# First edge stage of a four-layer graph network: scalar normalisation, sigmoid ends and the product with y0 on ScalarE, the running maximum as one scan

## The edit

Four parts, all in the first edge stage (`l == 0`); the other stages only index `kc` one slot further.

- The 8 normalising instructions of the scalar columns move from VectorE to ScalarE (8 activations with scale 1/std and bias -mu/std; VectorE makes the bias).
- The products of both tensor-product inputs with y0 (one 125x640 instruction each on VectorE) become 4 activations each on ScalarE, and so does the copy of the scalar columns.
- 0.5 * tanh + 0.5 moves from two VectorE instructions to three on ScalarE, right behind the tanh.
- The four steps of the running maximum become one `tensor_tensor_scan` over 4 heads x 5 slots, the first slot of each head carrying in the old maximum.

ScalarE's list is reordered with it: `norm_and_messages` is split into `norm_rows_t` (before the exponential) and `messages_in` (behind it).

```diff
                 def tp_inputs(src, y, dst, c, done):
...
-                    ve.tensor_copy(dst[:, :, C_S:C_S + CS], src[:, :, 96:F])
-                    c.step(ve.tensor_tensor(dst[:, :, C_YV:C_YV + F], src[:, :, 0:F],
-                                            bc(y[:, :, 0:1], (EP, T, F)), ALU.mult))
+                    if l:
+                        ve.tensor_copy(dst[:, :, C_S:C_S + CS], src[:, :, 96:F])
+                        last = ve.tensor_tensor(dst[:, :, C_YV:C_YV + F], src[:, :, 0:F],
+                                                bc(y[:, :, 0:1], (EP, T, F)), ALU.mult)
+                    c.step(last)
...
                 def norm_rows(tr):
-                    for i in range(2 * T):
-                        src = (GS, GD)[i // T][b]
-                        o = XN[:, i % T, 192 + CS * (i // T):192 + CS * (i // T) + CS]
-                        ve.tensor_scalar(o, src[:, i % T, 0:CS], lst[:, i, 0:1], lrs[:, i, 0:1],
-                                         ALU.subtract, ALU.mult)
+                    ve.scalar_tensor_tensor(lnb[:, :], lst[:, :, 0], -1.0, lrs[:, :, 0], op0=ALU.mult, op1=ALU.mult)\
+                      .then_inc(S["nb_done"], 1)
...
                 def first_outputs(tr):
+                    ve.tensor_copy(al[:, :, 0], mx[1 - b][:, :, T])
+                    ve.tensor_copy(mk[:, :, :], bc(kc[tr.q][:, :, 1].unsqueeze(1), (EP, H, T + 1)))
...
-                    for t in range(T):
-                        prev = mx[b][:, H * (t - 1):H * t] if t else mx[1 - b][:, H * (T - 1):]
-                        c.step(ve.scalar_tensor_tensor(mx[b][:, H * t:H * t + H], prev, kc[tr.q][:, t, 1:2],
-                                                       al[:, H * t:H * t + H], op0=ALU.add, op1=ALU.max))
+                    c.step(ve.tensor_tensor_scan(mx[b][:, :, :].rearrange("p h t -> p (h t)"),
+                                                 mk[:, :, :].rearrange("p h t -> p (h t)"),
+                                                 al[:, :, :].rearrange("p h t -> p (h t)"), 0.0, ALU.add, ALU.max))
...
-                    ve.wait_ge(S["tanh_done"], cnt(ph, "tanh_done", tr))
-                    ve.tensor_scalar(MG2[:, :, 96:F], SG[:, :, 0:CS], 0.5, 0.5, ALU.mult, ALU.add)
-                    c.step(ve.tensor_scalar(SG2[:, :, :], SG[:, :, CS:96], 0.5, 0.5, ALU.mult, ALU.add))
+                    ve.wait_ge(S["sg_done"], cnt(ph, "sg_done", tr))
...
@@ ScalarE
+                def scalar_rows(tr):
+                    ac.wait_ge(S["nb_done"], cnt(ph, "nb_done", tr))
+                    for i in range(2 * T):
+                        at = 192 + CS * (i // T)
+                        last = ac.activation(XN[:, i % T, at:at + CS], (GS, GD)[i // T][tr.b][:, i % T, 0:CS], ACT.Identity,
+                                             scale=lrs[:, i, 0:1], bias=lnb[:, i:i + 1])
+                    last.then_inc(S["xs_done"], 1)
+
+                def times_y0(tr, src, dst, done):
+                    for t in range(T):
+                        last = ac.activation(dst[:, t, C_YV:C_YV + F], src[:, t, :], ACT.Copy,
+                                             scale=y_in[tr.q][:, t, 0:1])
+                    last.then_inc(S[done], 1)
...
+                def messages_in(tr):
                     ac.wait_ge(S["ob_full"], ob_val(ph, tr, "M"))
                     ac.copy(MG[:, :, :].rearrange("p (b t) f -> p b (t f)", b=2), psO[0:EP, :, 0:2 * F])\
                       .then_inc(S["ob_evac"], 1)
...
+                    ac.copy(EE[:, :, C_S:C_S + CS], MG[:, :, 96:F])
+                    times_y0(tr, MG, EE, "ea_done")
...
                 def first_trip(tr):
...
                         second_outputs(tr.shift(-1))
+                    if tr.has(1, ETRIPS):
+                        scalar_rows(tr.shift(1))
                     for h in range(2):
                         ac.wait_ge(S["ob_full"], ob_val(ph, tr, f"o{h}"))
                         ac.copy(O[0][:, 2 * h:2 * h + 2, :], psO[0:EP, :, 0:288]).then_inc(S["ob_evac"], 1)
...
                     ac.activation(SG[:, :, :], O[0][:, :, 160:256], ACT.Tanh, scale=0.5)\
                       .then_inc(S["tanh_done"], 1)
+                    ac.wait_ge(S["tanh_done"], cnt(ph, "tanh_done", tr))
+                    for dst in (MG2[:, :, 96:F], E2[:, :, C_S:C_S + CS]):
+                        ac.activation(dst, SG[:, :, 0:CS], ACT.Identity, scale=0.5, bias=half[:, 0:1])
+                    ac.activation(SG2[:, :, :], SG[:, :, CS:96], ACT.Identity, scale=0.5, bias=half[:, 0:1])\
+                      .then_inc(S["sg_done"], 1)
                     if tr.has(1, ETRIPS):
-                        norm_and_messages(tr.shift(1))
-                        radial_out(tr.shift(1))
+                        norm_rows_t(tr.shift(1))
 
                     ac.wait_ge(S["d_ready"], cnt(ph, "d_ready", tr))
                     ac.activation(pc[:, :, :], dd[:, :, :], ACT.Exp).then_inc(S["exp_done"], 1)
+                    ac.wait_ge(S["mg2_done"], cnt(ph, "mg2_done", tr))
+                    times_y0(tr, MG2, E2, "e2a_done")
+                    if tr.has(1, ETRIPS):
+                        messages_in(tr.shift(1))
+                        radial_out(tr.shift(1))
                     inputs_t(tr)
```

More of the change, by code:

```diff
@@ L117 @@
                          msg_done=1, xn_done=1, e2_done=1, d_ready=1, exp_done=1, tanh_done=1, sq_done=1,
+                         nb_done=1, xs_done=1, ea_done=1, mg2_done=1, e2a_done=1, sg_done=1,
                          stat_done=1, pow_done=1, gp=0, d_norm=0, d_in=0, d_post=0, d_fin=0)
@@ L123 @@
                          sig_done=int(_l == 3), gpn=3)
-for _ph, _n in dict(E0=dict(gp=1, d_norm=1, d_in=2, d_post=13, d_fin=10), E1=dict(d_in=2, d_post=5),
+for _ph, _n in dict(E0=dict(gp=1, d_norm=1, d_in=2, d_post=8, d_fin=10), E1=dict(d_in=2, d_post=5),
                     E2=dict(d_in=2, d_post=5), E3=dict(d_in=2, d_post=5),
@@ L391, in gnn_kernel @@
         y_in = [sb(f"y_in{q}", [EP, T, 4]) for q in range(EBUF)]
-        kc = [sb(f"kc{q}", [EP, T, 3]) for q in range(EBUF)]
+        kc = [sb(f"kc{q}", [EP, T + 1, 3]) for q in range(EBUF)]
         yc = [sb(f"yc{q}", [EP, T, 6]) for q in range(EBUF)]
@@ L403, in gnn_kernel @@
         lrs = sb("lrs", [EP, 2 * T, 2])
+        lnb = sb("lnb", [EP, 2 * T])
+        half = sb("half", [EP, 1])
         mhalf = sb("mhalf", [128, 4 * T])
@@ L424, in gnn_kernel @@
         LK = sb("LK", [EP, T, CS])
-        al = sb("al", [EP, T * H])
-        mx = pair("mx", [EP, T * H])
+        al = sb("al", [EP, H, T + 1])
+        mk = sb("mk", [EP, H, T + 1])
+        mx = pair("mx", [EP, H, T + 1])
         dd = sb("dd", [EP, 2, T * H])
@@ L474, in gnn_kernel @@
             "pe_ring", "act_ring", "ob_full", "ob_evac", "ob_used", "f_done", "prod_done", "e_done", "msg_done",
-            "xn_done", "e2_done", "d_ready", "exp_done", "tanh_done", "sq_done", "stat_done", "pow_done",
+            "xn_done", "e2_done", "d_ready", "exp_done", "tanh_done", "sq_done",
+            "nb_done", "xs_done", "ea_done", "mg2_done", "e2a_done", "sg_done", "stat_done", "pow_done",
             "r_done", "rstd_done", "y_done", "agn_done", "ang_done", "sin_done", "t2_done", "coef_done", "co_done",
@@ L666, in load_attrs @@
                     sp.dma_start(y_in[q][:, :, :], y_v[tr.lin(1, 0)]).then_inc(S4["ldy"][q], 16)
-                    sp.dma_start(kc[q][:, :, :], k_v[tr.lin(1, 0)]).then_inc(S4["ldy"][q], 16)
+                    sp.dma_start(kc[q][:, 1:, :], k_v[tr.lin(1, 0)]).then_inc(S4["ldy"][q], 16)
                 for g in range(2):
@@ L775, in _ @@
             gp.memset(wk_one[:, :], 1.0).then_inc(w_zero, 1)
+            gp.memset(half[:, :], 0.5).then_inc(w_zero, 1)
+            for q in range(EBUF):
+                gp.memset(kc[q][:, 0, :], -BIG).then_inc(w_zero, 1)
             for b in range(2):
                 gp.memset(OUT[b][:, :, :], 0.0).then_inc(w_zero, 1)
-                gp.memset(mx[b][:, :], 0.0).then_inc(w_zero, 1)
-            gp.wait_ge(w_zero, N_CLEAR + 12)
+                gp.memset(mx[b][:, :, :], 0.0).then_inc(w_zero, 1)
+            gp.wait_ge(w_zero, N_CLEAR + 17)
             gp.affine_select(out=ident[:, :], in_=ident[:, :], compare_op=ALU.not_equal, fill=1.0, base=0,
@@ L801, in gathers @@
                         gp.sem_inc(go, 1)
+                        if l == 0:
+                            wait(gp, S["xs_done"], cnt(ph, "xs_done", tr.shift(-2)))
+                            gp.sem_inc(go, 1)
                     for j in range(T):
@@ L959, in squares, with norm_rows_t @@
                       .then_inc(S["sq_done"], 1)
-                def norm_and_messages(tr):
+                def scalar_rows(tr):
[10 more added lines that the diff above has]
+                    last.then_inc(S[done], 1)
+                def norm_rows_t(tr):
                     for c in range(2):
@@ L968, in norm_and_messages @@
                       .then_inc(S["ob_evac"], 1)
+                    if tr.has(-1, ETRIPS):
```

(64 more changed lines are left out.)

## The program it belongs to

```python
s_n = (s - mu) * rsqrt(var + EPS) * gamma_s + beta_s        # v_n alike, by its rms
msg_s = (s_n @ Ws_src)[src] + (s_n @ Ws_dst)[dst]           # msg_v alike
m1_s, m1_v = _cg_tp(msg_s, msg_v, y0, y1, w1...)            # w * s * y0, w * v * y0, s x y1, v . y1, v x y1
a = (m1_s @ W_alpha).reshape(e, H, AS_)
a = sum(where(a > 0, a, 0.2 * a) * alpha_dot, axis=-1)
amax = segment_max(a, dst); ex = exp(a - amax[dst])         # softmax over a node's edges
val_s = m1_s @ Ws_val; val_v = m1_v @ Wv_val
val_v = val_v * sigmoid(val_s @ Wg); val_s = sigmoid(val_s)
m2_s, m2_v = _cg_tp(val_s, val_v, y0, y1, w2...)
agg = segment_sum(alpha * (m2 @ W_vlin), dst)
```

## The kernel as it stood

| | |
|---|---|
| median of 3 runs | 5574.11 us (5570.76 to 5581.68) |
| profiled execution, its own time | 5563.64 us |
| its span in the trace | 5561.8 us |
| PE busy in the span | 4125.0 us (74%) |
| DVE busy | 4029.2 us (72%) |
| POOL busy | 3494.7 us (63%) |
| ACT busy | 2297.7 us (41%) |

### Profiler output for the unedited kernel

The page is one execution under the profiler, slowest core; times in us unless marked ns, Lnnn a source line. Parts: engine busy times, 40 slices in busy tenths (PEclk is TensorE's granted clock), DMA queues, the critical chain, the costliest instruction groups (busy, mean ns, idle before and its releaser), DMA issues.

```text
span 5561.8 us, 97015 instructions
## 1 busy us (share of the span) xinstructions
PE 4125.0 (74%) x19471; PEld 3062.5 (55%) x19471; DVE 4029.2 (72%) x14486; ACT 2297.7 (41%) x4802; POOL 3494.7 (63%) x4409
## 2 busy tenths in 40 slices
PE   1588888888856658878666667787566699997787
PEld 1466666666645554545455544554455555554665
DVE  2588888888869985454588875555688766665998
ACT  0233333333325553333244443333355544443777
POOL 2477777777734447888544447888565677775444
PEclk9677787778778778888755558888777699998999
DMA  5411111111118872222355542222477522223776
GB/s 173 150 35 36 36 36 35 34 35 36 36 53 230 233 203 53 53 54 53 102 165 170 166 132 54 55 55 55 133 213 214 170 59 61 60 61 97 235 235 207
DMA packets 760876, 594.36 MB, mean 107 GB/s; under 512 B 307759, under 2 KB 643135, under 8 KB 760720
## 3 DMA queue, kind: packets, MB, share of 16 engines
q1 hardware_dynamic: 603152, 449.29, 27.9%
q0 software_dynamic: 157568, 143.55, 11.0%
HBM read 361.87 MB, written 245.17 MB: 109 GB/s over the span
## 4 chain that ended last, share of the span: by engine, by line
DVE 34%; PE 20%; issue 16%; POOL 14%; DMA 7%; ACT 4%; SPq 3%; DVEq 1%; POOLq 1%; ACTq 0%
POOL agg L820 6%; PE ps L1142 5%; DVE nbs L1871 5%; DMA agg<-OUT,scid 3%; PE ps L1226 3%; DVE AGN L1818 3%; POOL G L790 3%; PE ps L1252 3%; DVE R L1847 3%; DVE nmv L1878 2%; PE ps L1314 2%; DMA es_in<-in_edge_attr 2%; DVE R L1859 2%; SPq L678 2%; PE ps L1256 2%
## 5 line engine op out<-in xcount | busy, mean ns | idle before, releaser
L820 POOL DMA_INDIRECT agg<-OUT,scid x800 | 1043.0, 1304 | 326.7 <-issue 259.6
L1532 DVE TENSOR_TENSOR PR<-ps,WT 128x500 f32<-128x500 f32 (+1 forms) x500 | 329.8, 676 | 703.8 <-PE ps L1314 683.2
L1371 PE MATMUL ps<-nwm,WT 128*128 128x128 f32 (+1 forms) x3136 | 612.1, 356 | 185.7 <-DVE R L1847 181.6
L1371 PEld LDWEIGHTS ps<-nwm,WT 128*128 128x128 f32 x3136 | 543.0, 251 | 277.9 <-DVE R L1847 233.7
L1252 PE MATMUL ps<-rb,PR 128*125 128x193 f32 (+2 forms) x1600 | 547.3, 430 | 94.8 <-ACT O L1013 43.0
L790 POOL DMA_INDIRECT G<-tab_a,gidx x400 | 516.0, 1290 | 136.1 <-issue 127.6
L790 POOL DMA_INDIRECT Y<-in_x,gidx x300 | 414.3, 1381 | 208.7 <-issue 208.7
L874 POOL TENSOR_TENSOR nrs<-nrs,mhalf 128x4 f32<-128x4 f32 x392 | 411.5, 1050 | 71.8 <-POOL nrs L873 71.8
L1142 PE MATMUL ps<-ident,es_in 125*16 125x125 f32 (+2 forms) x800 | 156.4, 333 | 336.1 <-DMA es_in<-in_edge_attr 331.6
L1871 DVE BATCH_NORM_STATS2 nbs<-R 128x6 f32<-128x160 f32 x1568 | 393.9, 314 | 13.5
L949 ACT ACTIVATE WT<-ps 128x500 f32<-128x500 f32 (+1 forms) x500 | 293.0, 586 | 256.9 <-PE ps L1226 256.9
(11 more groups left out here) (255 smaller groups left out, 10196.0 us busy)
## 6 DMA issues: line engine op xcount, KB each, us to landing
X<-tab_a SPq DMA_DIRECT2D x196, 322.0 KB, 3.6
agg<-zeros SPq DMA_DIRECT2D x24, 1568.0 KB, 19.2
AG<-agg SPq DMA_DIRECT2D x98, 384.0 KB, 3.1
tab_a<-Y SPq DMA_DIRECT2D x100, 322.0 KB, 4.5
AG<-agg SPq DMA_DIRECT2D x98, 328.0 KB, 4.4
AG<-agg SPq DMA_DIRECT2D x98, 324.0 KB, 3.9
AG<-agg SPq DMA_DIRECT2D x98, 322.0 KB, 3.3
X<-tab_b SPq DMA_DIRECT2D x98, 322.0 KB, 4.2
```

What stands on the lines that cost most here:

```text
L820: gp.indirect_dma_start(agg[:, :], bass.IndirectOffsetOnAxis(ap=scid[b][:, j:j + 1], axis=0), OUT[b][:, j, :], None, bounds_check=AROWS - ...
L1371: pe.matmul(NPO[b][:, j // 2, o + 32:o + w], NT[b][:, j * NP:(j + 1) * NP], nwm[l][:, :], start=l < 3, stop=True, skip_group_check=l == 3)
```

## Measured

New time over old: 1.0164, so slower.

| | before | after |
|---|---|---|
| median | 5573.66 us (5570.76 to 5581.68, 4 runs) | 5664.3 us (5659.67 to 5672.38, 4 runs) |
| span of the profiled execution | 5561.8 us | 5657.8 us |
| DVE busy in the span | 4029.2 us | 3803.3 us |
| ACT busy in the span | 2297.7 us | 2628.5 us |
| one trip of the first edge stage | 28.73 us | 30.67 us |

The kernel became slower: ratio 1.0164, 95% interval 1.0151 to 1.0177. The trip is the mean distance between the exponentials of 49 trips, from 220.96 to 1600.06 us before and from 218.87 to 1690.98 us after. 50 trips at +1.94 us are 97 us; the span grew by 96 us.

What follows compares the result with a forecast made beforehand. The prediction took TensorE to set the first edge stage's trip: 1.2 us sigmoid ends plus 0.3 us overrun minus 0.9 us VectorE waits, +0.6 us times 50 trips, +30 us, giving 5604 us, range 5505 to 5660.

Steps and rivals of the forecast that it cites:

- The bottleneck: First edge stage: TensorE and VectorE look equally loaded, 763 and 769 us busy in 900; judged by who waits for whom.
- TensorE's waits for VectorE, 0.9 us a trip to win: First edge stage: TensorE's waits that VectorE ends, 0.9 us a trip, are all it could get back, 45 us in 50 trips.
- Three sigmoid ends, 1.2 us a trip, ahead of the emptying: Between the tanh and ScalarE's emptying of TensorE's bank: three added instructions, estimated at 1.2 us a trip (0.9 to 1.6).
- Rows of the scalar columns overrun their gap by 0.3 us: Eight normalising activations in ScalarE's 2.4 us gap before the O copies, estimated to overrun it by 0.3 us.
- the sum: First edge stage: 1.2 + 0.3 - 0.9 = +0.6 us a trip, times 50 = +30 us.
- an unknown that may move either way: TensorE's clock, about 0.79 in the first edge stage, which shifted waits can move either way; no size given.
- Passed on in full: The three sigmoid instructions' estimated 1.2 us ahead of the bank's emptying was counted whole as added TensorE wait.

## Afterwards

### Why the prediction named the right side and missed the size

The prediction was 5604 us, 30 us more than before; measured were 5664.3 us, 91 us more and just above the range.

**Main cause.** The change put three sigmoid activations between the tanh and the copy that empties TensorE's bank. They lengthen TensorE's idle time there from 1.1 to 2.3 us a trip, and with it its clock falls to the lower level ahead of the radial weights in every trip, 48 of 48, where it was 32 of 48 before; in the trip looked at, 14.8 of 30.7 us ran at a mean of 0.55. Shown three ways: the three activations alone, put into the old kernel, cost 76 of the 91 us; the changed kernel with them behind the copies took 5501.68 us instead of 5664.3; and with four useless matmuls in the idle time, nothing else moved, it took 5508.15 us. With the activations behind the copies TensorE's matmuls take 21.9 us a trip and its waits 5.4 us; ahead of them it is 25.7 and 5.0 us. The difference of 3.4 us between these trips is all time in the matmuls.

**The bottleneck: right in the main.** The prediction took TensorE, not VectorE, to set the trip. TensorE's busy time and its waits fill the trip, 24.2 + 4.5 us of 28.73 before and 25.7 + 5.0 of 30.67 after, and VectorE ended 0.9 us of these waits before and none after. VectorE's busy time fell from 857 to 657 us in 1,000, and the trip did not follow. Only in a third of the trips of before did VectorE hold TensorE up, as the next point shows.

**TensorE's waits for VectorE, 0.9 us a trip to win: right as a count, not as a gain.** They are 0.0 after, but they are 0.0 as well with the three activations alone on ScalarE and VectorE's other work as before. In the kernel before, TensorE waited for VectorE by more than 0.25 us in exactly the 16 trips that kept the upper clock through the radial weights. These were no shorter than the others: from one wait ahead of the last XN transposes to the next, 15 of them took 28.99 us on the mean, the 32 others 28.79 us. Where the clock falls early in every trip these waits go by themselves, and there is nothing to win.

**Three sigmoid ends, 1.2 us a trip, ahead of the emptying: right as a duration.** The wait grew by 1.23 us. The activations last 0.51, 0.49 and 0.39 us and overlap. The Trainium skill, "ScalarE: Activation LUTs", section "What ACT_TABLE_LOAD costs", gives 186 ns and 0.833 ns an element, and about 93 ns more for an operand read by pointer, as the bias is here; for 256 elements that makes an estimate of 492 ns, and the trace agrees with 492 and 508 ns.

**Rows of the scalar columns overrun their gap by 0.3 us: about 0.1.** TensorE's wait ahead of the second pair of first outputs grew from 0.73 to 0.83 us a trip.

**The step that failed: the sum had no term for the clock.** The prediction added 1.2 + 0.3 - 0.9 = +0.6 us of waits a trip; the waits did grow by about 0.5 us (4.5 to 5.0). That this comes out near is in part luck, as the 0.9 us would have gone with the clock alone. But TensorE's busy time for the same matmuls grew by 1.5 us a trip (842.28 us in 1,000 at 28.73 us a trip, 837.08 at 30.67), which is about 74 us in 50 trips, the greater part of the loss. The prediction had called the clock an unknown that may move either way, and put it at nothing. The trace of before could have said more: the same six matmuls of the radial weights took about 3 us in 16 trips and 5.4 us in 32, so the level that they met was not settled, and the change lengthened an idle time of TensorE ahead of them.

**"Passed on in full": only in part.** With the sigmoid ends on VectorE and the rest as changed, TensorE waits 1.1 us a trip ahead of the last XN transposes and 0.9 us at the radial weights; with them on ScalarE it is 2.3 and 0.0 us. Of 1.2 us more, 0.3 us remain in the sum of the waits (4.7 to 5.0 us). The kernel with the emptying late and the idle time filled (5508.15 us) is about as fast as the one with it early (5501.68 us), but that does not make a late emptying free. Fill and wait together take 2.5 us a trip there, 1.2 us more than the wait with the sigmoid ends behind the copies; 0.3 us of it come back at the radial weights, and 0.8 us because the other matmuls are faster (21.1 us a trip against 21.9, at a clock of 0.91 against 0.87).

**Why the parts do not add up.** The rest of the change alone wins 72 us and the sigmoid ends alone lose 76 us; the two together lose 91 us, not 4. With the clock down ahead of the radial weights in every trip TensorE no longer waits for VectorE, and VectorE's relief has nothing left to shorten. The 72 us are of the same kind: without the sigmoid ends on ScalarE, TensorE's waits sum to 4.7 us a trip, where they were 4.5 before, and what fell is its busy time, from 24.2 to 22.7 us, at a clock of 0.85 instead of 0.79.

**What stays open.** These runs show that the idle time at this one place decides. They do not show which measure of TensorE's work the clock follows: the total of named waits does not order the runs, with 5.4 us a trip at a clock of 0.87 (sigmoid ends behind the copies) against 4.5 us at 0.79 before. The four matmuls close the idle time and add work at once, and no run tells the two apart. The Trainium skill, "TensorE: Matmul & The Clock Gate", section "A second HAM failure mode: psum-queue depth-cycling", tells of a bf16 kernel whose clock swung between its two levels because TensorE idled briefly between groups of matmuls while its PSUM banks cycled. The traces here agree: in a cycle of two banks, idle times of 2.3 us and less went with a clock that fell and rose in every trip, 0.76 on the mean, and with the longest of them filled it was 0.91.

### What to carry to other kernels

Work that moves to an idle engine is judged by its place in that engine's list: 1.2 us of ScalarE behind the copy that TensorE waits for was free, ahead of it it cost the whole gain of 72 us and 91 us more. Where the trace of a stage shows the same matmuls at two levels of TensorE's clock, price an added idle time by the matmuls behind it at either level, not by its own length. A wait that is small on the mean may belong to a few trips: look which trips have it before it is counted as a gain. A few matmuls of no use in the idle time are a cheap test of whether the clock is the price: here four of them, 2.1 us a trip, won 156 us.

### What the runs showed of the hardware that was not expected

TensorE was slow to regain its upper clock although it was busy without a gap: in the trip after, 14.80 busy us of 14.80 (the message matmuls, radial weights of 16 rows, transposes) ran at a mean of 0.55, and the clock rose only about where the second outputs began, which ran at 0.97. A float32 matmul of 128x128 by 128x288 took about 0.5 us in the fill (16 entries of the trace for eight, 4.05 us). The scan over 20 elements took 0.20 us on VectorE, about as long as one of the four steps that it replaced (0.223 us).
